# Delaying a text tile's probabilities into the next image tile, with the first layer in two pieces

**Profiler page.** The page is one execution under the profiler, slowest core; times in us unless marked ns, Lnnn a source line. Parts: engine busy times, 40 slices in busy tenths (PEclk is TensorE's granted clock), DMA queues, the critical chain, the costliest instruction groups (busy, mean ns, idle before and its releaser), DMA issues.

```text
span 2896.7 us, 53875 instructions
## 1 busy us (share of the span) xinstructions
PE 2292.6 (79%) x18477; PEld 1637.2 (57%) x18477; DVE 1997.6 (69%) x4497; ACT 1602.2 (55%) x4030; POOL 1266.0 (44%) x1143
## 2 busy tenths in 40 slices
PE   4999999999999999589988888888870376666663
PEld 3766666666666666357766666677660133333332
DVE  4666767677666767567888888888863276666664
ACT  1455555555555555346766676667661266555553
POOL 1001101011001100001677777777778577777777
PEclk8999999999999999778887888788875688888886
DMA  3322322223222232100122111211111133332221
GB/s 87 88 82 75 88 77 82 84 77 87 77 82 85 76 87 80 58 12 24 36 50 52 38 35 43 44 32 31 28 29 17 46 93 86 82 86 73 62 64 28
DMA packets 211237, 178.31 MB, mean 62 GB/s; under 512 B 104151, under 2 KB 189382, under 8 KB 211031
## 3 DMA queue, kind: packets, MB, share of 16 engines
q1 hardware_dynamic: 176151, 158.92, 20.1%
q0 software_dynamic: 34880, 16.62, 3.1%
HBM read 114.99 MB, written 73.50 MB: 65 GB/s over the span
## 4 chain that ended last, share of the span: by engine, by line
PE 25%; issue 23%; POOL 21%; DVE 19%; ACT 7%; DMA 4%; POOLq 1%; DVEq 0%; SPq 0%; ACTq 0%
PE PS L558 20%; POOL slots_scratch L1222 16%; DVE TS L1312 5%; POOL out L1252 4%; DMA out<-OE,IDX 3%; ACT S L968 3%; PE PS L626 3%; ACT PR L968 2%; DVE SB_ L1339 2%; DVE mx L1338 2%; DVE SB_ L1336 2%; PE PS L605 1%; ACT L968 1%; DVE QT L1738 1%; POOL rr L1236 1%
## 5 line engine op out<-in xcount | busy, mean ns | idle before, releaser
L1222 POOL DMA_INDIRECT slots_scratch<-ROW,SLOT x432 | 538.9, 1248 | 129.6 <-issue 129.6
L1252 POOL DMA_INDIRECT out<-OE,IDX x436 | 458.6, 1052 | 151.4 <-issue 117.0
L968 ACT ACTIVATE S<-PS,b2c 128x448 f32<-128x448 f32 (+1 forms) x560 | 316.5, 628 | 143.9 <-PE PS L558 143.9
L1312 DVE SCALAR_TENSOR_TENSOR TS<-S,PA 128x448 f32<-128x448 f32 x448 | 273.9, 632 | 109.2 <-ACT S L968 99.5
L558 PE MATMUL PS<-WQ,XNT 64*119 64x128 f32 x2592 | 298.8, 338 | 19.4
L968 ACT ACTIVATE RX<-R 126x64 f32<-126x64 f32 x436 | 156.3, 429 | 267.5 <-DMA WE<-experts_scratch 267.5
L1209 POOL COPY XB<-XNt 77x128 f32<-77x128 f32 x96 | 31.3, 326 | 603.6 <-PE PS L558 504.9
L558 PE MATMUL PS<-H,w2c 64*128 64x224 f32 x2240 | 289.7, 387 | 0.0
L558 PEld LDWEIGHTS PS<-WQ,XNT 64*119 64x119 f32 x2592 | 221.5, 215 | 106.5 <-PE PS L558 70.8
L1196 POOL TENSOR_TENSOR strs<-st,halfneg 77x8 f32<-77x8 f32 (+1 forms) x25 | 42.1, 1685 | 479.4 <-DVE st L1285 479.4
L558 PE MATMUL PS<-TS,w3c 128*64 128x224 f32 x2240 | 232.5, 354 | 0.0
(11 more groups left out here) (236 smaller groups left out, 5239.6 us busy)
## 6 DMA issues: line engine op xcount, KB each, us to landing
PA<-in_x_pad SPq DMA_DIRECT2D x224, 145.0 KB, 2.9
PB<-in_x_pad SPq DMA_DIRECT2D x224, 116.0 KB, 2.8
WE<-experts_scratch SPq DMA_DIRECT2D x109, 193.5 KB
slots_scratch<-zeros SPq DMA_DIRECT2D x96, 178.5 KB, 2.7
R<-slots_scratch SPq DMA_DIRECT2D x109, 133.9 KB
X<-h_scratch SPq DMA_DIRECT2D x16, 803.2 KB
out<-ROW SPq DMA_DIRECT2D x16, 803.2 KB
h_scratch<-OT SPq DMA_DIRECT2D x112, 112.0 KB, 1.9
```

The costliest lines, as they stand in the source:

```text
L968: return nc.scalar.activation(o, i, f, **kw)
L1222: gp.indirect_dma_start(out=slots_d[:, :], out_offset=bass.IndirectOffsetOnAxis(ap=SLOT[par][:, j:j + 1], axis=0), in_=ROW[par][:, j, :], ...
L1252: gp.indirect_dma_start(out=out_rows, out_offset=bass.IndirectOffsetOnAxis(ap=IDX[q][:, k4:k4 + 1], axis=0), in_=OE[q][:, k4, :], in_offse ...
L1312: ve.scalar_tensor_tensor(TS[0:m, c, :].rearrange("p (r w) -> p r w", w=HW), S[0:m, c, :].rearrange("p (r w) -> p r w", w=HW), 1.0, views( ...
```

**Old kernel.**

- time, median of 3: 2909.7 us (2907.43 to 2911.97)
- the profiled execution's own time: 2898.77 us
- its span: 2896.7 us
- TensorE busy in the span: 2292.6 us, 79%
- VectorE busy: 1997.6 us, 69%
- ScalarE busy: 1602.2 us, 55%
- TensorE busy in 200 to 1100 us: 838.94 of 900 us
- VectorE, ScalarE busy there: 634.12, 477.15 us
- granted TensorE clock there: 0.98

**Task.**

```python
def _L0_tok_ref(x, W1, b1, W2, b2, W3, b3):
    t = _unfold3x3(x)
    h1 = relu(einsum('bld,dc->blc', t, W1) + b1)
    s = sigmoid(einsum('blc,cd->bld', h1, W2) + b2)
    out = einsum('bld,dc->blc', t * s, W3) + b3
def _L0_txt_ref(...):
    for l in range(6):
        xn = _layernorm(x, ln1_w[l], ln1_b[l])
        qkv = xn.reshape(B, S, 8, 8).transpose(0, 2, 1, 3)
        scores = einsum('bhsd,bhtd->bhst', qkv, qkv) * scale + bias
        out = einsum('bhst,bhtd->bhsd', softmax(scores), qkv)
        x = x + out
        xn = _layernorm(x, ln2_w[l], ln2_b[l])
        h = gelu(xn @ w1[l] + b1[l], approximate=False)
        x = x + (h @ w2[l] + b2[l])
```

**Patch.** Where two text tiles stand beside neighbouring image tiles (`held_over`), the transposes of the first one's probabilities move from behind the mix to behind the next image tile's gates 0 and 1, and their copy by ScalarE from behind the exponential to between the next tile's tanhs 1 and 2. The values go from behind gates 0 and 1 to behind gates 2 to 4. The first layer of the tile after is in two pieces, chunks 0 to 2 ahead of the scores and 3 and 4 behind them. VectorE's division and residual move from ahead of the copy of the stored tile to between products 3 and 4. A half layer has nine steps, of which seven take in a text tile held over.

```diff
--- before.py
+++ after.py
@@ -329,6 +329,11 @@
         GB = NB // 2
         FFW = 144
 
+        def held_over(t, final=False):
+
+
+            return BESIDE[t] is not None and BESIDE[(t + 1) % HALF_STEPS] is not None and not (final and t == HALF_STEPS - 1)
+
         def half_layers(eng, step):
 
 
@@ -336,7 +341,7 @@
             for l in range(LAYERS - 1):
                 for d in (1, 2):
                     step(l, d, d % 2)
-            step(LAYERS - 1, 1, 1)
+            step(LAYERS - 1, 1, 1, final=True)
 
         def tile_at(l, d, t):
 
@@ -568,13 +573,15 @@
                     return pb[:, r0:r0 + 4, 0:HW]
                 return pa[:, 2 + r0:6 + r0, 2:2 + HW]
 
-            def conv(i, par, rounds):
-                pe.wait_ge(pa_in[par], 64 * rounds)
-                for c in range(NCH):
+            def conv(i, par, rounds, c0=0, c1=NCH):
+                if c0 == 0:
+                    pe.wait_ge(pa_in[par], 64 * rounds)
+                for c in range(c0, c1):
                     for half in range(2):
                         last = mm(PS[C * half:C * half + C, 0, 0:HALF], w1c[:, c, :], views(par, half, c),
                                   start=(c == 0), stop=(c == NCH - 1))
-                last.then_inc(z["conv_done"], 1)
+                if c1 == NCH:
+                    last.then_inc(z["conv_done"], 1)
 
             def hidden(i):
 
@@ -675,7 +682,7 @@
                 pe.wait_ge(z["ao_done"], j + 2)
                 ffn_up(k, 0)
 
-            def step(l, d, g, chain=True):
+            def step(l, d, g, chain=True, final=False):
 
                 k = l * 2 + d - 1
                 for t in range(HALF_STEPS):
@@ -683,33 +690,40 @@
                     _, par, rounds = tile_at(l, d, t + 1)
                     tt, before = BESIDE[t], BESIDE[t - 1]
                     started = chain or t > 0
+                    held = started and held_over(t - 1)
+                    jp = text_at(l, d, tt if tt is not None else 4) - 1
                     hidden(i)
                     if tt is not None:
                         j = text_at(l, d, tt)
                         text_turn(j, tt % 4)
                     gates(i, 0, 2)
+                    if held:
+                        text_probs_turn(jp)
+                    elif started and before is not None:
+                        text_values(jp, before % 4)
                     if started:
-                        if before is not None:
-                            text_values(text_at(l, d, tt if tt is not None else 4) - 1, before % 4)
                         turn_out(i - 1)
                     if tt is None and chain:
                         chain_tile(i, k, 1 - g, l, text_at(l, d, 3))
                     else:
                         gates(i, 2, NCH)
+                    if held:
+                        text_values(jp, before % 4)
+                        conv(i + 1, par, rounds, 0, 3)
                     if tt is not None:
                         if before is None and chain:
                             pe.wait_ge(z["f2_add"], k + 2)
                         text_scores(j)
-                    conv(i + 1, par, rounds)
+                    conv(i + 1, par, rounds, 3 if held else 0, NCH)
                     if tt is None and chain:
                         pe.wait_ge(z["gelu_done"], k * 2 + 1)
                         ffn_up(k, 1)
                     if started:
                         wait_first(z["mix_out"], i)
                     mix(i)
-                    if tt is not None:
+                    if tt is not None and not held_over(t, final):
                         text_probs_turn(j)
-                    elif chain:
+                    elif tt is None and chain:
                         ffn_down(k)
 
             conv(0, 0, 1)
@@ -1008,12 +1022,17 @@
             relu(0)
             square_ln(0)
 
-            def step(l, d, g, chain=True):
+            def probs_out(j):
+                act.wait_ge(z["ptr_done"], j + 1)
+                fn(PT[:, :, :], PS[0:SEQ, 6:8, 0:HALFS], ACT.Copy).then_inc(z["pt_done"], 1)
+
+            def step(l, d, g, chain=True, final=False):
                 k = l * 2 + d - 1
                 b0 = GB * (1 - g)
                 for t in range(HALF_STEPS):
                     i, _, _ = tile_at(l, d, t)
                     tt = BESIDE[t]
+                    held = (chain or t > 0) and held_over(t - 1)
                     if tt is None:
                         if chain:
                             chain_tanhs(i, k)
@@ -1026,7 +1045,10 @@
                         j = text_at(l, d, tt)
                         act.wait_ge(z["t_done"], j + 1)
                         fn(XT[:, :], PS[:, 0, 256:256 + SEQ], ACT.Copy).then_inc(z["xt_done"], 1)
-                        tanhs(i)
+                        tanhs(i, 0, 2)
+                        if held:
+                            probs_out(j - 1)
+                        tanhs(i, 2, NCH)
                         next_hidden(i)
                         if chain and t == 1:
                             square_ln(k * 2 + 1, b0, b0 + GB)
@@ -1034,8 +1056,8 @@
                             square_ln(k * 2 + 2, b0, b0 + GB)
                         act.wait_ge(z["soft_sub"], j + 1)
                         fn(PR[:, :, :], SB_[:, :, :], ACT.Exp).then_inc(z["exp_done"], 1)
-                        act.wait_ge(z["ptr_done"], j + 1)
-                        fn(PT[:, :, :], PS[0:SEQ, 6:8, 0:HALFS], ACT.Copy).then_inc(z["pt_done"], 1)
+                        if not held_over(t, final):
+                            probs_out(j)
                     add_bias(i)
 
             half_layers(act, step)
@@ -1414,12 +1438,14 @@
                     products(i, par, rounds, 0, 2)
                     if chain and before is None:
                         add_ffn(k, 1 - g)
+                    if started and before is not None and not held:
+                        attend_out(jp, GB * g + before)
                     if started:
-                        if before is not None:
-                            jp = text_at(l, d, tt if tt is not None else 4) - 1
-                            attend_out(jp, GB * (g if t else 1 - g) + before)
                         mix_out(i - 1, 1 - par, rounds - 1 + par)
-                    products(i, par, rounds, 2, NCH)
+                    products(i, par, rounds, 2, 4 if held else NCH)
+                    if held:
+                        attend_out(jp, GB * (g if t else 1 - g) + before)
+                        products(i, par, rounds, 4, NCH)
                     if tt is not None:
                         softmax(j)
                     if chain and t == 0:
```

**After the run.** Change in run time: -2.3%.

The time fell to 2843.21 us (median of 4, 2841.59 to 2846.52) from 2910.84 us (median of 4 runs of the kernel before, 2907.43 to 2912.49): a ratio of 0.9771, 95% interval 0.9754 to 0.9788, 67.6 us. In a second comparison, on another occasion, the unchanged kernel after took 2845.84 us beside 2904.61 us, 58.8 us less, ratio 0.9798 (0.9772 to 0.9825). The forecast was 2879 us with a range of 2860 to 2904.

A forecast was written before the change was run, and what follows sets the result against it. The prediction took TensorE to set the pace in the image and text stage, with a second loop about level. A mean gain of 0.3 to 0.45 us in 83 steps, likeliest 31 us in all, gave 2879 us, range 2860 to 2904.

The forecast's parts named there:

- the overlap: Image and text stage: next tile's text transpose and first gates (1.03 us) fill TensorE's 0.6 us wait in 83 steps.
- the granted clock "near full here, should stay": TensorE's granted clock in the image and text stage, near full, was to stay unchanged; no time was put down for it.
- The size of the step's gain: Mean gain per step in the image and text stage: 0.3 to 0.45 us, so 25 to 37 us in 83 steps.
- the split first layer: First layer in two pieces, on TensorE: perhaps 0.1 to 0.2 us more.
- a second loop: Softmax through attention output to scores: 8.8 us, 9.1 to 9.4 with hand-overs, about 9.7 where VectorE has a layer norm.
- just in time: Softmax starts about 7.2 us into a 9.3 us step; its exponential ends about 1.1 us into the next, needed about then.

**Why the gain was twice the forecast.**

The prediction was right on the direction and on what the overlap does to a step, left out the clock's part, and so was wrong on the size: it forecast 31 us less (2879 us, 2860 to 2904), and the kernel became 67.6 us faster in the first comparison (2910.84 to 2843.21 us) and 58.8 us faster in the second (2904.61 to 2845.84 us).

**The main cause: the gap closed.** In the kernel before, TensorE waited 0.6 to 0.7 us after each mix for the exponential of the text tile beside it, 47.2 us in 76 waits of 900 us. The change gives it the next tile's text transpose and gates 0 and 1 to do meanwhile. A held step fell from 9.89 to 9.43 us, which is 38 us in 83 steps. (A held step is one that takes in the text tile put off by the step before.) With TensorE made to wait for the exponential at the start of each held step again, and the new order kept, the step was 10.0 us and the kernel took 2894.84 us: 49 us of the time hang on this overlap.

**The step that failed: the granted clock "near full here, should stay".** The forecast read it as a mean, 0.98, and did not ask what the missing 0.02 was. It was 11 stretches at half clock in the stage, 51 us long in all, each begun 2.5 to 2.9 us after the transposes that had waited in the gap. With the gap filled by two useless matmuls of 128 columns and nothing moved, the kernel before took 2886.35 instead of 2904.02 us at the same 9.89 us a step, and no such stretch was left within the stage. So 17.7 us of the gain are the clock's (16.6 us in the profiled stage), and the forecast had no term for them. The new order seems to be enough too: with TensorE made to wait again in each held step, in the one trace of that kernel none of those 82 waits was followed by such a stretch. The profiled stage then adds up: 1112.1 us before, 1095.5 us with the gap filled, and 1055.7 us in the second profile of the kernel after. The last 39.8 us stand in the held steps: 832.1 us together with the gap filled, 792.2 us in the kernel after, 0.46 us less in most and 0.55 us less in those with layer-norm work. In the first profile the stage took 1058.1 us with three stretches at half clock instead of one.

That filling a short wait can take such stretches away is borne out a second time. With the first layer in one piece, TensorE waited 1.13 us in each held step, had 24 of them and the kernel took 2961.89 us; with that wait filled by four useless matmuls it had none and took 2916.86 us. In the Trainium skill, the page "TensorE: Matmul & The Clock Gate", section "A second HAM failure mode: psum-queue depth-cycling", says that frequent short idling between groups of matmuls makes the clock go back and forth between its two levels and costs throughput. The two filled kernels agree with it, but the 82 waits of some 0.50 us in the new order brought no such stretch; here the slow stretches show in the matmuls themselves too, twelve of which took 2.61 instead of 1.41 us. The entry on throttled time in "Terms" of the same page of the Trainium skill puts the penalty at that time multiplied by the share of pulses withheld, half of it at half clock. By that, 82 us would cost an estimated 41 us in the one-piece kernel, and some 39 us were measured. In the kernel before it would give an estimated 26 us for 51 us, and 16.6 us were measured: TensorE had slack there, since the gap took up part of a slow stretch. Two steps with 6.8 us at half clock took 13.0 us, 3.1 us more than the usual 9.89, and each was followed by one of 9.2 us, in which the wait was missing.

**The size of the step's gain: 0.46 us, where 0.3 to 0.45 was taken.** TensorE's own time grew by 0.14 us (9.89 less 0.60 is 9.29, and 9.43 came out); the forecast had put down 0.1 to 0.2 us for the split first layer. What was too low was the average: a second loop through softmax, tanhs and attention output was reckoned at 9.1 to 9.4 us and at 9.7 us wherever VectorE has layer-norm work. It never bound. Held steps with layer-norm work took 9.43 us like the others (some 10.0 us before), and ScalarE still waited 0.32 and 0.20 us for TensorE in such a step. The sum laid operations end to end that wait for TensorE anyway; VectorE idles ahead of the text keys (91.1 us in 41 waits of 900 us), and the layer norm goes into that idle time. That is 7 us of the miss.

**What held.** That the exponential would be just in time: it ended 0.66 us ahead of the transposes. And the two pieces are needed: with the first layer in one piece the step was 10.49 us and the kernel slower than before by 2.0% (2961.89 us), since the values now stand behind the gates and the scores must wait for the attention output; chunks 0 to 2 cover that wait.

**What stays open.** Why a wait brings a stretch in one place and none in another. In the old order (mix, wait, transposes, gates 0 and 1, values) 11 stretches followed 92 waits of mostly 0.6 to 0.7 us in the kernel before. The same order remains around the text tiles that are not held over, and there 6 stretches followed 39 waits of 0.50 us in three profiles: two of the kernel after, one of that kernel with TensorE made to wait. In the new order with the wait put back none followed 82 waits. With the first layer in one piece 24 went with 83 waits of 1.13 us. So the length of the wait does not tell them apart. Wherever there were stretches, the values, 16 short matmuls of 9 columns that take 1.27 us, stood right ahead of the wait or some 1.7 us behind its end; in the new order with the wait they come 3.5 us behind it (701.60 to 705.07 us). That this is the reason is not shown, as no run moved the values alone. Also, 17.7 us for the clock and about 41 us for the steps (2886.35 less 2845.84 us) make up the second comparison's 58.8 us; the 9 us more of the first are not explained. The kernel before ranged from 2896 to 2912 us over all comparisons. The mean granted clock is on record for 25 of these executions and goes with the time only loosely (correlation -0.5), so its stretches at half clock are not shown to be the reason. What lies outside the stage took 1781 to 1789 us in the seven profiled executions, another few microseconds that the change does not explain.

**What to carry to other kernels.**

A wait of a fraction of a microsecond on the engine that sets the pace is worth its own length times its count, and, depending on what stands next to it, it may bring half-clock stretches besides: look at the granted clock in short stretches, not at its mean, before saying that it stays. If the same matmul group shows two durations with a factor of almost two, a clock term belongs in the sum; filling the gap with matmuls that nobody reads is a cheap way to measure it. When an order is changed to close a gap, see what the moved work now stands in front of: without the split, this change would have opened a larger gap elsewhere.

**What the runs showed that was not expected.**

- Useless matmuls made a kernel faster: 192 of them by 17.7 us (2904.02 to 2886.35 us), 332 by 45.0 us (2961.89 to 2916.86 us).
- The scores' matmuls began 0.14 us after the residual's end when TensorE had been idle for 1.13 us (706.87 to 707.01 us), and 0.06 us after it when the wait had been filled (711.12 to 711.18 us). The steps of that kernel are 10.39 instead of 10.49 us, about that much less; where the time goes in the first case is not shown.
- Waits of about the same length were followed by half-clock stretches in one order of the work (6 in 39 waits of 0.50 us) and by none in another (82 waits of 0.53 us on average).
